# Joined values written in place, the layer's weights loaded behind the first tiles, and one pair's planes placed behind the choice

## The diff under test

Four things are changed. The joined values: `cwcT` gets zeros in columns 0 to 11 and the turned channel weights in columns 12 to 23, so the product with Wv comes out on rows 12 to 23 of a 25-row bank. `G` is zeroed by GpSimd first, and VectorE adds the bank to it; the copy to `Vp` and the transfer into `G` are gone. The loads: w1, w2 and their biases are issued once 11 tiles of the first group are pooled, and the fourth x tile is issued by ScalarE's queue. The order: the three parts of `fuse` leave the tiles of the first group for slots within the routing and the choice, and the second group's second pair makes its planes and tokens behind the choice. `L` lies in another buffer.

```diff
@@ -227,13 +227,15 @@
             if op[0] not in ("pool", "fetch") or (op[0] == "pool" and TILES * m + op[3] >= SETUP_TILES) \
                     or (op[0] == "fetch" and TILES * m + op[3] >= SETUP_TILES):
                 front.append((slot, op))
-    front += [(pieces * (m + 1) + 4, ("fuse", 0, m)) for m in range(3)]
     end = pieces * GRP // PAIR + 3
     first, at = routing(0, end)
     front += first + [(at + 0.5 * r, ("choose", 0, r)) for r in range(ROUNDS)]
+    front += [(end + 34.5, ("fuse", 0, 0)), (at - 4.5, ("fuse", 0, 1)), (at + 0.2, ("fuse", 0, 2))]
     front += choosing(0, at + 0.5 * ROUNDS + 1)
     front += pooling(1, 0, steadily(end + 9, 0.95))
-    front += pooling(1, 1, steadily(end + 29, 0.65))
+    late = pooling(1, 1, steadily(end + 29, 0.65))
+    front += [(at + 0.5 * ROUNDS + 1.7 + 0.5 * (op[0] == "tok") if op[0] in ("planes", "tok") else slot, op)
+              for slot, op in late]
     plan = [in_order(front + turning(0, at + 0.5 * ROUNDS + 3))] + opening(0, False)
     for slot, op in in_slots(pooling(1, 2, steadily(1, 0.24))):
         plan[min(slot, len(plan) - 1)].append(op)
@@ -517,7 +519,6 @@
         w1T = scratch(DC, 2, F1)
         G = scratch(Z, D)
         Gc = scratch(Z, D)
-        Vp = scratch(C, D)
         w2_sum = both[0:DC, 0:2 * (HID + D)] \
             .rearrange("p (o f) -> p o f", o=2)
         wa_in = Pb[0:DC, :, :, :].rearrange("p a b c -> p (a b c)")[:, 0:3 * 2 * D].rearrange("p (m o d) -> p m o d", m=3, o=2)
@@ -526,14 +527,14 @@
         cw_in = early[:, 0:D]
         cwc = early[:, D:2 * D]
         mean = sb("mean", [Z, 2])
-        cwcT = sb("cwcT", [DC, 2, C])
+        cwcT = sb("cwcT", [DC, 2, Z])
         QKp = sb("QKp", [DC, 2, 2, 13])
         wr_in = wtok[0:E, :, :, :].rearrange("p a b c -> p (a b c)")
         RT = sb("RT", [DC, 2, E])
         GcT = sb("GcT", [DC, 2, Z])
         gb = sb("gb", [DC, 2, 2])
         GgT = on_tok[0:DC, 1, 0:2 * ZS].rearrange("p (a b) -> p a b", a=2)
-        L = P1[0:DC, :, :, :].rearrange("p a b c -> p (a b c)")[:, 0:2 * U].rearrange("p (c e z) -> p c e z", c=2, e=E)
+        L = UT[0:DC, :, :].rearrange("p i t -> p (i t)")[:, 3 * 2 * D:3 * 2 * D + 2 * U].rearrange("p (c e z) -> p c e z", c=2, e=E)
         b1_in = M[0:1, :]
         b2_in = oT[0:1, :, :].rearrange("p a b -> p (a b)")[:, 0:3 * D].rearrange("p (a b) -> p a b", a=3)
         A_rep = on_tok[0:13, 0, 0:128].rearrange("p (a b) -> p a b", a=8)
@@ -548,7 +549,7 @@
         zeroed = sem("zeroed")
         zeroed_dve = sem("zeroed_dve")
         turn_full, turn_free = sem("turn_full"), sem("turn_free")
-        su_dve, su_pe, su_act, su_dma = sem("su_dve"), sem("su_pe"), sem("su_act"), sem("su_dma")
+        su_dve, su_pe, su_act, g_zero = sem("su_dve"), sem("su_pe"), sem("su_act"), sem("g_zero")
         bias_in = sem("bias_in")
         misc_full = [sem(f"misc_full{s}") for s in range(MISC)]
         misc_free = [sem(f"misc_free{s}") for s in range(MISC)]
@@ -646,7 +647,7 @@
         turns.append(([(wr_in[:, DC * c:DC * c + DC], E * c, E, DC) for c in range(2)],
                       RT[:, :, :].rearrange("p c e -> p (c e)")))
         turns.append(([(cwc[:, DC * c:DC * c + DC], C * c, C, DC) for c in range(2)],
-                      cwcT[:, :, :].rearrange("p c e -> p (c e)")))
+                      cwcT[:, :, C:2 * C]))
         turns.append(([(Gc[:, DC * c:DC * c + DC], Z * c, Z, DC) for c in range(2)],
                       GcT[:, :, :].rearrange("p c e -> p (c e)")))
         NT = len(turns)
@@ -674,29 +675,27 @@
             for m, w in enumerate((Wq, Wk, Wv)):
                 sp.dma_start(wa_in[:, m, :, :], w.rearrange("(o p) d -> p o d", p=DC)).then_inc(w_in, 16)
             sp.dma_start(cw_in[:, :], cw).then_inc(w_in, 16)
-            sp.dma_start(G[0:C, :], cw).then_inc(w_in, 16)
-            sp.dma_start(G[2 * C:Z, :], bv.rearrange("(a d) -> a d", a=1)).then_inc(w_in, 16)
             for m, b in enumerate((bq, bk)):
                 for c in range(2):
                     sp.dma_start(QKp[:, m, c, 12:13], b[DC * c:DC * c + DC].rearrange("(p a) -> p a", a=1)) \
                         .then_inc(w_in, 16)
+            sp.wait_ge(g_zero, 1)
+            sp.dma_start(G[0:C, :], cw).then_inc(w_in, 16)
+            sp.dma_start(G[2 * C:Z, :], bv.rearrange("(a d) -> a d", a=1)).then_inc(w_in, 16)
             sp.dma_start(wr_in[:, :], w_router).then_inc(w_in, 16)
             for m, b in enumerate((gamma, beta)):
                 for c in range(2):
                     sp.dma_start(gb[:, m, c:c + 1], b[DC * c:DC * c + DC].rearrange("(p a) -> p a", a=1)) \
                         .then_inc(w_in, 16)
+            for t in range(NX + 1, NX + SETUP_TILES):
+                sp.wait_ge(pooled, t - NX + 1)
+                sp.dma_start(xt[:, t % NX, :], x_tile(0, t)).then_inc(x_in[t % NX], 16)
+            sp.wait_ge(pooled, TILES * GRP // PAIR - 1)
             sp.dma_start(w1_in[:, 0:10, :], w1[0:1280, :].rearrange("(f p) d -> p f d", p=128)).then_inc(w12_in, 16)
             sp.dma_start(w1_in[0:F1 - 1280, 10, :], w1[1280:F1, :]).then_inc(w12_in, 16)
             sp.dma_start(w2_in[:, :, :], w2.rearrange("(o p) f -> p o f", p=DC)).then_inc(w12_in, 16)
             sp.dma_start(b1_in, b1.rearrange("(a f) -> a f", a=1)).then_inc(w12_in, 16)
             sp.dma_start(b2_in[:, 0:2, :], b2.rearrange("(a o f) -> a o f", a=1, o=2)).then_inc(w12_in, 16)
-            sp.wait_ge(pooled, 1)
-            sp.dma_start(xt[:, 0, :], x_tile(0, NX)).then_inc(x_in[0], 16)
-            sp.wait_ge(su_act, 2)
-            sp.dma_start(G[C:2 * C, :], Vp).then_inc(su_dma, 16)
-            for t in range(NX + 1, NX + SETUP_TILES):
-                sp.wait_ge(pooled, t - NX + 1)
-                sp.dma_start(xt[:, t % NX, :], x_tile(0, t)).then_inc(x_in[t % NX], 16)
             sp.wait_ge(late_free, len(late_turns))
             sp.wait_ge(su_dve, 8)
             sp.dma_start(w2T[DC:DC + 1, NF + 1, :], b2_in[:, 2, :]).then_inc(bias_in, 16)
@@ -756,11 +755,11 @@
                         for c in range(2):
                             for d in range(2):
                                 mm = pe.matmul(banks[0][0:DC, 12 * (2 * m + c):12 * (2 * m + c) + 12],
-                                               wa_T[:, m, d, DC * c:DC * c + DC], cwcT[:, d, :],
+                                               wa_T[:, m, d, DC * c:DC * c + DC], cwcT[:, d, C:2 * C],
                                                start=(d == 0), stop=(d == 1))
                     mm.then_inc(su_pe, 1)
                     for d in range(2):
-                        mm = pe.matmul(banks[1][0:C, 0:D], cwcT[:, d, :], wa_T[:, 2, d, :],
+                        mm = pe.matmul(banks[1][0:Z, 0:D], cwcT[:, d, :], wa_T[:, 2, d, :],
                                        start=(d == 0), stop=(d == 1))
                     mm.then_inc(su_pe, 1)
                     pe.wait_ge(su_dve, 3)
@@ -946,7 +945,7 @@
 
             def hidden(at, G_, dg, i):
                 if at.section == "pro":
-                    pe.wait_ge(su_act, 3)
+                    pe.wait_ge(su_act, 2)
                     pe.wait_ge(bias_in, 16)
                 pe.wait_ge(UT_ready, GRP * G_ + i + 1)
                 for b in range(NF // 2):
@@ -1068,17 +1067,20 @@
             act.wait_ge(w_in, 16 * W_LOADS)
             for t in range(1, NX):
                 act.dma_start(xt[:, t, :], x_tile(0, t)).then_inc(x_in[t], 16)
+            act.wait_ge(pooled, 1)
+            act.dma_start(xt[:, 0, :], x_tile(0, NX)).then_inc(x_in[0], 16)
             for n_, (parts, dst) in enumerate(turns):
                 if n_ == NT - 1:
                     act.wait_ge(su_pe, 1)
                     act.copy(QKp[:, :, :, 0:12], banks[0][0:DC, 0:48].rearrange("p (m c k) -> p m c k", m=2, c=2)) \
                         .then_inc(su_act, 1)
-                    act.wait_ge(su_pe, 2)
-                    act.copy(Vp, banks[1][0:C, 0:D]).then_inc(su_act, 1)
                 act.wait_ge(turn_full, n_ + 1)
                 rows_ = parts[0][3]
                 cols = parts[-1][1] + parts[-1][2]
-                act.copy(dst, misc_ps[n_ % MISC][0:rows_, 0:cols]).then_inc(turn_free, 1)
+                src = misc_ps[n_ % MISC][0:rows_, 0:cols]
+                if len(dst.shape) == 3:
+                    src = src.rearrange("p (c e) -> p c e", c=2)
+                act.copy(dst, src).then_inc(turn_free, 1)
             def fuse(at, G_, dg, part):
 
                 if part < 2:
@@ -1494,6 +1496,7 @@
             dve.memset(a_tok[:, :, :, 12:14], 1.0)
             dve.memset(zs[:, :, :], 1.0)
             dve.memset(A_rep[:, :, :], 0.0)
+            dve.memset(cwcT[:, :, :], 0.0)
             dve.memset(S_rep[:, :], 0.0)
             dve.memset(onT[DC:DC + 1, :, :], 1.0).then_inc(zeroed_dve, 1)
             dve.wait_ge(zeroed_dve, 2)
@@ -1516,7 +1519,8 @@
             dve.tensor_scalar(cwc[:, :], cw_in[:, :], mean[0:C, 1:2], None, ALU.subtract).then_inc(su_dve, 1)
```

(4 more changed lines are left out.)

## The computation

```python
# x: (64, 12, 224, 224); patch 16, so 14 x 14 = 196 tokens of D = 192 per image
pooled = x.reshape(64, 12, 14, 16, 14, 16).sum(axis=(3, 5))
h = einsum('bcij,ce->bije', pooled, channel_weights).reshape(64, 196, 192)

Z = layernorm(h)                                  # first attention, one head of 192
h = h + softmax((Z Wq^T + bq)(Z Wk^T + bk)^T / sqrt(192)) (Z Wv^T + bv)

x = layernorm(h)                                  # mixture of 4 nested experts
probs = softmax(einsum('bnc,ec->bne', x, w_router))
gate, idx = top_k(swapaxes(probs, 1, 2), 98)      # 98 of 196 tokens for each expert
y  = layernorm(x) * gamma + beta
hh = sum over the experts that chose a token of (y * in_mask[e]) w1^T + b1
x_mlp, q, k, v = split(hh)                        # 768, then 12 heads of 16
y2 = concat(gelu(x_mlp), softmax(q k^T / 4) v)
o  = (y2 w2^T + b2) * out_mask[e], weighed by gate and summed over the experts
h  = h + x + o[..., :192] + o[..., 192:]
```

## The kernel as it stood

| what | before |
| --- | --- |
| median of 3 runs | 1775.73 us (1774.58 to 1777.63) |
| profiled execution | 1772.98 us, span 1771.2 us |
| TensorE matmul busy | 1519.9 us (86%) |
| VectorE busy | 1218.1 us (69%) |
| ScalarE busy | 848.6 us (48%) |
| GpSimd busy | 249.4 us (14%) |
| chain that ended last | PE 50%, DVE 25%, issue 13%, DMA 5% |

### Profiler output for the unedited kernel

How to read it: one execution, slowest core, us unless ns; L and a number is a source line. 1 busy time by engine, 2 the same in 40 slices (tenths; PEclk the granted TensorE clock), 3 DMA queues, 4 the chain that set the end, 5 groups by cost and what they waited for, 6 DMA issues and landing times.

```text
span 1771.2 us, 34644 instructions
## 1 busy us (share of the span) xinstructions
PE 1519.9 (86%) x12440; PEld 1260.6 (71%) x12440; DVE 1218.1 (69%) x2822; ACT 848.6 (48%) x1935; POOL 249.4 (14%) x318
## 2 busy tenths in 40 slices
PE   1364689998998899989998899999899889989998
PEld 1233567777786777778787777778677778878786
DVE  3847678766887578865887568875787567563552
ACT  0101355545554555545654554545554555546654
POOL 2012002200121002200121002210022002110000
PEclk9757689989999999999999989989998899989999
DMA  9867376706573357606664356615656151102220
GB/s 225 233 166 195 89 179 158 188 15 161 148 187 99 85 148 178 184 16 158 156 168 117 76 145 168 180 40 136 165 149 148 35 145 45 42 19 59 50 53 15
DMA packets 99598, 218.03 MB, mean 123 GB/s; under 512 B 61371, under 2 KB 75877, under 8 KB 88678
## 3 DMA queue, kind: packets, MB, share of 16 engines
q10 hardware_dynamic: 11904, 149.33, 31.3%
q1 hardware_dynamic: 87526, 66.49, 16.5%
HBM read 186.57 MB, written 28.90 MB: 122 GB/s over the span
## 4 chain that ended last, share of the span: by engine, by line
PE 50%; DVE 25%; issue 13%; DMA 5%; POOL 3%; ACT 2%; SPq 1%; DVEq 0%; ACTq 0%; POOLq 0%
PE bank L1051 13%; DVE psums L1256 10%; DVE peaks L1456 6%; PE bank L956 6%; PE bank L986 5%; PE bank L1020 5%; PE bank L1005 4%; DMA qs<-shiftT 3%; POOL var L1585 3%; PE bank L968 2%; PE bank L879 2%; PE bank L830 2%; PE bank L1029 2%; PE bank L943 2%; DVE qk L1445 1%
## 5 line engine op out<-in xcount | busy, mean ns | idle before, releaser
L1456 DVE TENSOR_REDUCE peaks<-bank 98x2 f32<-98x392 f32 x768 | 423.6, 563 | 170.3 <-PE bank L986 149.3
L1205 ACT ACTIVATE Pb<-bank 98x392 f32<-98x392 f32 x768 | 374.9, 497 | 300.1 <-PE bank L1005 250.9
L1256 DVE TENSOR_REDUCE psums<-xt 112x2 f32<-112x512 f32 x672 | 425.7, 677 | 27.1 <-DVE peaks L1456 9.7
L1051 PE MATMUL bank<-w2T,hid 128*98 128x192 f32 x1536 | 311.4, 342 | 0.0
L986 PE MATMUL bank<-ks,qs 96*98 96x196 f16 x1536 | 268.4, 261 | 42.8 <-DVE peaks L1456 37.9
L1005 PE MATMUL bank<-qs,ks 97*98 97x196 f16 x1536 | 268.3, 258 | 22.1 <-DMA qs<-shiftT 20.2
L986 PEld LDWEIGHTS bank<-ks,qs 96*98 96x98 f16 x1536 | 165.5, 128 | 132.7 <-DVE peaks L1456 66.2
L1051 PEld LDWEIGHTS bank<-w2T,hid 128*98 128x98 f32 x1536 | 249.5, 176 | 3.5
L1005 PEld LDWEIGHTS bank<-qs,ks 97*98 97x98 f16 x1536 | 167.3, 130 | 34.5 <-DMA qs<-shiftT 22.9
L1020 PE MATMUL bank<-Pb,vals 98*32 98x196 f32 x3072 | 171.9, 342 | 1.2 <-ACT Pb L1205 1.2
L1613 POOL TENSOR_TENSOR fin<-fin,both 98x384 f32<-98x384 f32 x64 | 63.9, 999 | 732.9 <-DVE fin L1481 732.9
(11 more groups left out here) (183 smaller groups left out, 1783.6 us busy)
## 6 DMA issues: line engine op xcount, KB each, us to landing
xt<-in_x_dram ACTq DMA_DIRECT2D x93, 1568.0 KB, 9.0
qk_scratch<-qk SPq DMA_DIRECT2D x64, 294.0 KB, 4.1
qs<-qk_scratch SPq DMA_DIRECT2D x192, 73.5 KB, 3.0
ks<-qk_scratch SPq DMA_DIRECT2D x192, 73.5 KB, 3.1
out_dram<-fin SPq DMA_DIRECT2D x64, 147.0 KB
xt<-in_x_dram SPq DMA_DIRECT2D x3, 1568.0 KB, 8.8
qs<-shiftT SPq DMA_DIRECT2D x128, 2.3 KB
hid<-in_L_ffn_w_dram SPq DMA_DIRECT2D x1, 1440.0 KB
```

The source lines that it names most:

```text
L1051: mm = pe.matmul(misc_ps[slot][0:HT, D * h:D * h + D], lhs, w2T[0:w, f, :], start=(f == 0), stop=(f == NF + 1))
L1205: act.activation(Pb[:, (H * i + h) % NP, :, :].rearrange("p a b -> p (a b)"), score_ps[s][0:HT, 0:2 * T], ACT.Exp, scale=float(DH) ** -0.5 ...
L1256: last = dve.tensor_reduce(psums[:, m % 2, t, 2 * p:2 * p + 2], v[:, 2 * p:2 * p + 2, :, :], AX.XY, ALU.add)
L1456: dve.tensor_reduce(peaks[:, h // 6, :, h % 6], peak_ps[s][0:HT, 0:2 * T].rearrange("p (q k) -> p q k", q=2), AX.X, ALU.max, negate=True). ...
```

## On the chip

The kernel now needs 1.2% less time.

The kernel after takes 1759.51 us (median of 4 runs, 1740.76 to 1763.03) against 1776.68 us before (1774.58 to 1781.03): a ratio of 0.9883, with a 95% interval of 0.9848 to 0.9918, or some 17 us. The profiled execution took 1757.22 us, span 1755.4 us.

A forecast was written before the change was run, and what follows sets the result against it. VectorE, with the x tiles it pools, was taken to pace the front up to the first group's selection, and TensorE the steady part behind. 19 + 7 - 3.5 = 22.5 us saved, forecast 1753 us, range 1746 to 1762.

The forecast's parts named there:

- wait for the joined values: Front of the launch: VectorE's 26.91 us wait for a transfer sitting behind the weight loads goes, some 19 us saved.
- wait behind the product for M: Front: VectorE waits 9.71 us because that product precedes a token product on TensorE; about 7 us comes back.
- 3.5 us to be paid in the routing: Added cost: about 2.5 us for the sum of w2 in VectorE's routing chain, 1 us for the M product.
- the second wait: VectorE's 9.71 us behind the M product; tiles' transfers pace that stretch too, so about 7 us returns.
- The product for M fits into the choice: Some 15.4 us on TensorE between row products at 172.09 and the choice's return at 189.29; just fits, 1 us added.

## Review

### Why the prediction was right in its range and too large in its sum

**What was forecast.** 1753 us, from 19 us for VectorE's wait for the joined values, 7 us for its wait behind the product for M, and 3.5 us to be paid in the routing, 22.5 us in all. Measured were 1759.51 us, some 17 us faster, within the range of 1746 to 1762.

**The main cause of the gain.** The front of the launch is bound by the transfers of the first group's twelve x tiles, and the change clears their way: it takes the 2448 KB of w1 and w2 out from among the first tiles, and the product for M out of TensorE's queue, where it stood ahead of the third pair's tokens. The tokens of the first group are taken (VectorE's copy to `wtok`, ahead of the routing) at 100.46 us instead of 118.79. With the new orders alone, weights still loaded first, they are taken at 112.14. With the late loads on top, and the joined values still sent by their transfer, they are taken at 99.63 and 102.83 in two profiles. So, on top of the orders' 6.65 us, the late loads (and the fourth tile's move to ScalarE's queue, which went with them) are worth 9.3 to 12.5 us. No run loads the weights late without the new orders, and none parts the weights from the fourth tile, so what each is worth by itself is not shown. An estimate from the trace agrees: 2448 KB at the 241 GB/s that the tiles got in the kernel after are 10.4 us.

**Which step failed: the wait for the joined values counted in full, at 19 us.** VectorE did go on at 22.73 us instead of 42.36, 19.6 us sooner, as forecast. But it then waits for a tile ten times, 20.8 us in all. In the kernel before, the tiles landed in their three buffers while VectorE stood, and it pooled what lay there one tile behind the other, so most of its 26.91 us was time in which the transfers worked ahead: they were busy at 0.99 from 24 to 40 us. Nor did the joined values sit behind the weights alone, as the prediction has it; the fourth tile stood ahead of them in the same queue, was issued at 13.89 and landed 28.3 us later. With the values in place alone, weights still loaded first, VectorE had its bank at 22.33, stood until 30.41 for the second tile, and the tokens were taken 6.5 us sooner instead of 19. Beside late loads and new orders (in the kernel after, with the transfer put back or left out) the same part is worth between -0.8 and 3.1 us at that mark, in two pairs of profiles: put back, the transfer held VectorE for 8.65 us from its issue on, and VectorE caught up with the tiles by the seventh. The sum at the taking of the tokens was forecast as 26 us (19 for this wait and 7 for the one behind the product for M) and is 18.3; the 19 us are 11.7 us there (12.4 in a second profile), for the values in place and the late loads together, and most of them belong to the loads. That the time fell within the range is in part luck: the gain from the loads, to which the prediction gave no term, filled most of what the wait did not give.

**The tiles' own pace is the bound.** The stretches of the two kernels in which VectorE waits for each tile (us, busy time of PE, PEld, DVE, ACT and POOL, granted clock, transfers' share, GB/s), before and then after:

```profile
70.00:96.00 26.00, 13.07 (x40) 6.90 (x41) 17.78 (x31) 2.54 (x6) 2.60 (x5) 0.50 1.01 279
```

```profile
57.50:91.70 34.20, 4.01 (x15) 2.28 (x14) 21.57 (x38) 0.62 (x2) 2.59 (x5) 1.00 1.01 241
```

Both keep the transfer engines busy throughout, but at 279 and at 241 GB/s: from one wait to the next there were 6.30 us for a tile of 1568 KB in the mean before (70.68 to 95.88 us) and 6.83 us after (57.49 to 91.66 us). (The granted clock of 1.00 in the second line is not TensorE's speed there; the last section shows it.) This is not a mark of the kernel: the one with the transfer put back had 6.50 and 6.94 us in its two profiles. The prediction said that transfers pace the stretch of the second wait, and did not carry this to the whole front. That the tiles are the bound was shown by halving the bytes of the fourth to the twelfth tile in the kernel after, with all else as it was (the first group's sums are then of other data): the tokens were taken 21.0 us sooner, and the median fell to 1735.16 us.

**What held.** The product for M fits into the choice, at the same granted clock of 0.50 as before: it ends at 171.36, 1.42 us ahead of the return of the choice. The work moved into the routing costs 1.8 us (from the taking of the tokens to the spreading of the choice, VectorE's first operation behind the 13 rounds and their return: 71.6 us before, 73.4 us after) where 3.5 were counted. The second wait, VectorE's 9.71 us behind the product for M, gave back 6.65 us where about 7 were counted, when the new orders alone took it away. In the kernel after no engine waited for the weights.

**What stays open.** From the spreading of the choice to the end, profiles of these kernels took 1573.9 to 1586.1 us, though the work there is the same in all but one moved pair of planes. Two profiles of the kernel after had 1581.5 and 1583.8 us, two with the transfer put back 1573.9 and 1575.5 us, with 175.2 and 191.2 us against 164.2 and 176.0 us of TensorE at its lower clock of 1.2 GHz. Within the kernel before the time goes with the clock: of twelve runs on one chip, the fastest (span 1760.3 us) had the highest mean granted clock, 0.929, and the slowest (1780.6 us) the lowest, 0.917. Between kernels the clock explains a part at most, as 175.2 and 176.0 us at the lower clock stand beside 1581.5 and 1575.5 us. Why either comes out so was not found. The medians carry it too: the values in place alone and the orders alone gained 17.7 and 11.4 us, of which their traces place 7.5 and 4.4 us in the front. A difference of some us between such medians is therefore no measure of a part of the front, and what the values in place gave by themselves, 17.7 us in the median, stays open for the 10 us that no front mark shows.

### What to carry to other kernels

A long wait of the engine that sets the pace is worth only what its next input allows: look at when the inputs behind the wait have landed, and where they lie ready in their buffers while it stands, count the change of the transfers' end and not the length of the wait. What is not needed early goes behind the stream that is: here loading 2448 KB of weights late was worth 9.3 to 12.5 us at the taking of the tokens, on top of the new orders, where taking away alone the longest wait of VectorE, 26.91 us, was worth 6.5 us.

### What the runs showed of the hardware

The small transfer of the joined values (9 KB) was followed by VectorE 19.75 us after its issue when it stood in one queue behind the weights and the fourth tile, and 8.65 us after it when only tiles of the other queue were under way. Its issue in the kernel before, with the fourth tile ahead of it, and in the kernel with the transfer put back (start, us, queue of SyncE, line):

```profile
13.89 0.32 SPq L694 DMA_DIRECT2D xt<-in_x_dram  x1
22.61 0.85 SPq L696 DMA_DIRECT2D hid<-hid  x1
```

```profile
23.11 0.87 SPq L691 DMA_DIRECT2D hid<-hid  x1
```

The Trainium skill, DMA: Bandwidth & Descriptors, section Queues, rings and completion order, states that the queues of SyncE and ScalarE have rings on the same 16 engines, which take turns between rings and consume each in order; both numbers agree with that.

The same tiles, with the engines busy at 1.01 in each case, moved at 279 and 241 GB/s in the traces of the kernel before and the kernel after, and at 264 and 249 GB/s in the two traces of the kernel with the transfer put back. What sets this rate was not found.

TensorE's granted clock reads 1.00 (2.4 GHz) in the kernel after up to 110 us, but the matmuls of the planes there ran as at the lower level (1.2 GHz). The six that make a pair's planes took 2.13 us in that stretch and 2.13 us in the kernel before where the granted clock was 0.50, and 1.18 us later in the kernel after at a granted clock of 1.00. The lines of the kernel after, of the kernel before, and again of the kernel after:

```profile
76.27 2.13 PE L829 MATMUL bank<-spread_p,cst 112*24 112x196 f32 x6 [17.25 <-POOL spread_p L1581]
```

```profile
88.63 2.13 PE L830 MATMUL bank<-spread_p,cst 112*24 112x196 f32 x6 [11.66 <-POOL spread_p L1576]
```

```profile
211.83 1.18 PE L829 MATMUL bank<-spread_p,cst 112*24 112x196 f32 x6
```

So the granted clock of that stretch is no measure; the length of like matmuls is. The Trainium skill, TensorE: Matmul & The Clock Gate, section What's actually happening, states that the slow state is the default and activity releases it; the slow matmuls of the front agree with the first half of that. The second half is not borne out by the product for M: TensorE was busy with it for 15.30 of 15.30 us in the kernel before (90.70 to 106.00 us) and for 15.46 of 15.50 us in the kernel after (155.90 to 171.40 us), at a granted clock of 0.50 each time. The lengths bear this out: a matmul of 384 columns took 0.72 us in it (2.88 us for four), twice the 0.355 us of one of 196 columns in the slow planes.
